# Decoder layer on one core: the delta-rule stage split into head, rest and late part, and the late part of one batch interleaved with the head of the next

**Profiler page.** One profiled execution on the slowest core, in us unless ns is written; L12 is line 12 of the kernel. 1 busy time (PEld: TensorE's weight loads), 2 busy tenths in 40 slices (PEclk: granted clock), 3 DMA queues, 4 the chain that ended last, 5 costly groups with the idle time before them and its releaser, 6 DMA issues. The chain is left out here.

```text
span 1598.2 us, 25750 instructions
## 1 busy us (share of the span) xinstructions
PE 1284.7 (80%) x9008; PEld 1039.2 (65%) x9008; DVE 1055.2 (66%) x2387; ACT 737.7 (46%) x1185; POOL 397.5 (25%) x303
## 2 busy tenths in 40 slices
PE   4886898688879778887888798788765299999992
PEld 3674776576567557755765675576443189999992
DVE  4976865895689378748856893785343256776764
ACT  1321765476365636554653556366467033333320
POOL 4203103331322241133113222411112112322223
PEclk8998999899899989998999899899777599999996
DMA  7100000000100000000001000000200114444314
GB/s 301 45 1 24 5 1 21 8 22 1 28 8 15 8 22 11 11 22 9 22 1 28 9 15 2 21 9 14 105 11 13 49 22 104 125 138 108 96 21 125
DMA packets 37827, 64.07 MB, mean 40 GB/s; under 512 B 8573, under 2 KB 27494, under 8 KB 34762
## 3 DMA queue, kind: packets, MB, share of 16 engines
q1 hardware_dynamic: 28250, 44.75, 8.5%
q0 software_dynamic: 9456, 17.71, 5.1%
HBM read 39.36 MB, written 22.09 MB: 38 GB/s over the span
## 5 line engine op out<-in xcount | busy, mean ns | idle before, releaser
L1285 DVE SCALAR_TENSOR_TENSOR acc<-vpad,msw,acc 128x256 f32<-128x256 f32 x736 | 326.9, 513 | 5.1
L1000 ACT ACTIVATE nhat<-bank 120x512 f32<-120x512 f32 x320 | 174.0, 601 | 68.6 <-PE bank L557 67.9
L557 PE MATMUL bank<-ixp,sel 97*120 97x256 bf16 x640 | 116.1, 298 | 62.5 <-ACT nhat L1000 49.3
L1107 ACT ACTIVATE nhat<-nhat 120x2048 f32<-120x2048 f32 x80 | 153.5, 1919 | 4.4
L557 PE MATMUL bank<-masks 128*128 128x512 bf16 x496 | 133.8, 409 | 23.0 <-DVE o L1392 15.0
L1000 ACT ACTIVATE W<-bank 128x512 f32<-128x512 f32 x168 | 95.7, 598 | 106.6 <-PE bank L557 61.4
L1783 POOL TENSOR_TENSOR prod<-gs,Qs 128x512 f32<-128x512 f32 x40 | 52.4, 1310 | 369.7 <-ACT gs L1000 248.4
L557 PE MATMUL bank<-w_part,hT_part 128*128 128x256 f32 x1152 | 140.1, 284 | 0.0
L557 PEld LDWEIGHTS bank<-w_part,hT_part 128*128 128x128 f32 x1152 | 138.7, 192 | 0.0
L557 PE MATMUL bank<-xeT_part,w_part 128*128 128x512 f32 (+1 forms) x768 | 137.2, 340 | 1.5 <-DVE xeT_part L1595 1.5
L557 PEld LDWEIGHTS bank<-ixp,sel 97*120 97x120 bf16 x640 | 74.9, 143 | 92.1 <-ACT nhat L1000 71.3
(11 more groups left out here) (257 smaller groups left out, 2540.2 us busy)
## 6 DMA issues: line engine op xcount, KB each, us to landing
w<-in_w SPq DMA_DIRECT2D x16, 1024.0 KB, 9.4
expert_in<-gs POOLq DMA_DIRECT2D x6, 1056.0 KB, 13.1
xe<-expert_in SPq DMA_DIRECT2D x8, 792.0 KB, 6.3
xT<-in_xT SPq DMA_DIRECT2D x8, 256.0 KB, 2.8
xT_fusion<-in_xT SPq DMA_DIRECT2D x8, 256.0 KB, 2.6
x_tok<-in_x_tok SPq DMA_DIRECT2D x8, 256.0 KB, 2.6
y_rows<-x SPq DMA_DIRECT2D x8, 256.0 KB, 3.6
fx<-y_rows SPq DMA_DIRECT2D x8, 256.0 KB, 5.1
```

What stands on the lines that cost most here:

```text
L557: return nc.tensor.matmul(o, lhsT, rhs, start=first, stop=last)
L1000: nc.scalar.activation(dst, view(bank), func, **kw).then_inc(was_read(ring, use), 1)
L1107: act.activation(nhat[half][:, :, :], nhat[half][:, :, :], ACT.Relu, scale=-1.0, bias=1.0).then_inc(sem["nhat"], 1)
L1285: ins = dve.scalar_tensor_tensor(dst, src, w, dst, ALU.mult, ALU.add)
```

**Timings so far.**

| | before |
|---|---|
| median of 3 runs | 1597.38 us (1596.78 to 1597.82) |
| profiled execution: time, span | 1600.05 us, 1598.2 us |
| busy TensorE (PE) | 1284.7 us, 80% |
| busy VectorE (DVE) | 1055.2 us, 66% |
| busy ScalarE (ACT) | 737.7 us, 46% |
| busy GpSimd (POOL) | 397.5 us, 25% |
| granted TensorE clock, mean | 0.91 |

**Computes.**

```python
q, k, v = (silu(short_conv(x @ W)) for W in (Wq, Wk, Wv))   # 4 taps, causal
beta = sigmoid(x @ Wb)
q, k = l2norm(q), l2norm(k)
attn = -(k * beta) @ k.T * strict_lower          # per head
# ... row by row: attn becomes the inverse of a unit triangular matrix
u, w = attn @ (v * beta), attn @ (k * beta)
# scan over chunks: u -= w @ S; o = q @ S + (q @ k.T * incl_lower) @ u; S += k.T @ u
ms = (concat(dwconv3(v), dwconv15(v), dwconv31(v)) @ kernel_mix) @ channel_mixer
gates = concat(x, mean|ms|, mean|delta|, mean|v|)
wts = softmax(gelu(gates @ fusion_w1 + b1) @ fusion_w2 + b2)
o = wts[0] * ms + wts[1] * delta + wts[2] * v
x1 = layernorm(x + (o * rsqrt(mean(o * o) + 1e-5) * o_norm_w) @ Wo)
```

**Change tried.** Stage A is cut into A1 (the head: sums to T8, the first eight products of the inverse), A2 (the rest, from W to the output o1) and L (the late part, from mix to norm). A step now runs A2 of batch i+1 first, and then L of batch i+1 and A1 of batch i+2 segment by segment in turns. L has a ring of its own on one PSUM bank, which it shares with F; A keeps two banks. The late buffers no longer lie in those of the inverse, and ScalarE copies v once more for L. F stands at places 4 to 16 of a step; the taps of a batch are divided: 70 beside L and A1, 28 beside A2 of the next step. `stream` issues its products for the first and the last batch alone; those ahead of gramT, T8T, T32T and TT are gone altogether. The F buffers pre, y and th shrink from three copies to one or two.

```diff
-LATE = ["u0", "S0", "u1", "o1", "mix", "ms", "statT", "hid", "logit", "fuse", "gate", "rms", "oT",
-        "attn", "norm"]
+HEAD = INVERSE.index("W")
 SEGMENTS = dict(
-    A=["sums", "k_tok", "k_chan"] + INVERSE + LATE,
+    A2=INVERSE[HEAD:] + ["u0", "S0", "u1", "o1"],
+    L=["mix", "ms", "statT", "hid", "logit", "fuse", "gate", "rms", "oT", "attn", "norm"],
+    A1=["sums", "k_tok", "k_chan"] + INVERSE[:HEAD],
...
-TAPS_AT = [3, 3, 3, 5, 3, 4, 4, 4, 4, 3, 4, 4, 5, 2, 4, 9, 4, 4, 4, 6, 2, 4, 0, 3, 4, 4]
+TAPS_HERE = [2, 2, 3, 2, 2, 2, 2, 2, 2, 2, 3, 2, 2]
+TAPS_NEXT = [3] * 14 + [4] * 7
...
 BESIDE = dict(
-    A=range(LAST), T=range(len(TAPS_AT)),
-    B=[0, 1, 2, 4, 6, 7, 8, 9, 10, 12, 12, 13, 14, 16, 17, 18, 19, 20, 21, 25, 26, 27, 27, 27,
-       28, 30, 32, 33, 34, 34, 35],
-    R=[2, 3, 4, 4, 6, 6, 6, 8, 9, 10, 11, 12, 13, 15, 17],
-    F=[22, 23, 25, 25, 26, 26, 28, 28, 29],
+    A2=range(16),
+    L=[16, 17, 20, 21, 24, 26, 28, 30, 32, 34, 36],
+    A1=[18, 19, 22, 23, 25, 27, 29, 31, 33, 35, 37],
+    T2=range(13), T1=range(17, 38),
+    B=[0, 1, 2, 3, 4, 5, 6, 8, 8, 9, 10, 11, 11, 13, 13, 14, 15, 16, 17, 19, 20, 21, 23, 24, 25,
+       27, 28, 29, 31, 32, 33],
+    R=[1, 2, 3, 3, 4, 5, 5, 7, 8, 9, 10, 11, 12, 13, 14],
+    F=[4, 5, 6, 7, 8, 13, 13, 14, 16],
 )
...
-        F = bank_ring(ctx, nc, "F", F_USES, psum[3:4])
-        A = bank_ring(ctx, nc, "A", A_USES, psum[0:3])
+        F = bank_ring(ctx, nc, "F", F_USES, psum[2:3])
+        L = bank_ring(ctx, nc, "L", L_USES, psum[2:3])
+        A = bank_ring(ctx, nc, "A", A_USES, psum[0:2])
...
-        y1 = W[0][0][:, :, :].rearrange("p (a h) t -> p a (h t)", a=2)
-        ms = W[0][2][:, :, :].rearrange("p (a h) t -> p a (h t)", a=2)
+        late = [sb(f"late{n}", [P, 2, T]) for n in range(2)]
+        y1 = late[0]
+        ms = sb("ms", [P, 2, T])
...
-        hdn = [W[n][1][:, :, :].rearrange("p (a h) t -> p a (h t)", a=2) for n in range(2)]
+        hdn = late
...
             def stream(ring, i, use, n):
 
+                if not (isinstance(i, int) and i in (0, B - 1)):
+                    return
...
             with pe.Fori(2, B - 2) as i:
-                run(A=stage_a(i + 1), B=stage_b(i), R=stage_r(i - 1), F=stage_f(i + 2))
-            run(A=stage_a(B - 1), B=stage_b(B - 2), R=stage_r(B - 3))
+                run(A2=stage_a2(i + 1), B=stage_b(i), R=stage_r(i - 1), F=stage_f(i + 2),
+                    L=stage_l(i + 1), A1=stage_a1(i + 2))
+            run(A2=stage_a2(B - 1), B=stage_b(B - 2), R=stage_r(B - 3), L=stage_l(B - 1))
...
             def stage_l(i):
                 yield "mix"
+                act.activation(vg[:, :, :], vt[:, :, :], ACT.Copy)
+                read_out(L, i, "mix", y1[:, :, :], halves)
```

More of the change, by code:

```diff
@@ L256, in decoder_layer @@
         xt_sb = sb("x_tok", [P, NC, D])
-        pre = sb("pre", [P, 3, 2, 3 + T])
-        y = sb("y", [P, 3, 2, T])
-        th = sb("th", [P, 3, 2, T])
+        pre = sb("pre", [P, 2, 3 + T])
+        y = sb("y", [P, 2, T])
+        th = sb("th", [P, 2, 2, T])
         qk = sb("qk", [P, 2, 2, T])
@@ L269, in decoder_layer @@
         vt = sb("vt", [P, NC, D])
+        vg = sb("v_gate", [P, NC, D])
         vb = sb("vb", [P, NC, D])
@@ L296, in decoder_layer @@
         wts = sb("wts", [P, NC * H, 3])
-        o1 = W[1][2][:, :, :].rearrange("p (a h) t -> p a (h t)", a=2)
+        o1 = late[1]
         o2 = sb("o2", [P, NC, D])
@@ L301, in decoder_layer @@
         rrms = sb("rrms", [P, NC * H])
-        oT = W[1][0][:, :, :].rearrange("p (a h) t -> p a (h t)", a=2)
+        oT = late[0]
         bns = sb("bns", [P, NC, 6])
@@ L627, in stage_f @@
                 pe.wait_ge(sem["xT_in"], total("xT_in", i, 16))
-                if not (isinstance(i, int) and i < 3):
-                    wait_read(R, pe, i - 3, "pos")
+                if not (isinstance(i, int) and i < 2):
+                    wait_read(L, pe, i - 2, "attn")
                 chan_product(F, i, "k_proj", wqkv_sb[:, 1, :, :], xT_sb)
@@ L634, in stage_f, with inverse_steps @@
                 chan_product(F, i, "q_proj", wqkv_sb[:, 0, :, :], xT_sb)
[L636 to L659, removed]
+            def inverse_steps(i):
                 def chunk(c):
@@ L711, in stage_a, with stage_a1, stage_a2 @@
                                                   [f"T32T{c}"])
-                waits = {"gramT": 8, "T8T": 5, "T32T": 5, "TT": 5}
-                for name in INVERSE:
-                    yield name
-                    if name in waits:
-                        stream(A, i, f"{name}0", waits[name])
+                return steps
+            def stage_a1(i):
+                yield "sums"
+                bank = take(A, pe, i, "sums")
+                stream(A, i, "sums", 4)
+                pe.wait_ge(sem["sq"], total("sq", i, 2))
+                for c in range(NC):
+                    for t in range(2):
+                        for hf in range(2):
+                            at = c * 8 + t * 4 + hf * 2
+                            mm(wide(bank, at, 2), sq[:, t, hf, c * P:(c + 1) * P],
+                               widened(headsel_sb[:, :]))
+                for c in range(NC):
+                    for k in range(2):
+                        last = mm(wide(bank, 16 + c * H, H), xT_sb[:, k, c * P:(c + 1) * P],
+                                  widened(wb_sb[:, k, :]), k == 0, k == 1)
+                last.then_inc(A["filled"], 1)
+                yield "k_tok"
+                turn_chans(A, i, "k_tok", qk[:, 1, :, :])
+                pe.wait_ge(sem["silu"], total("silu", i, 2))
+                turn_chans(A, i, "v_tok", vpad[:, :, PAD:])
+                yield "k_chan"
+                stream(A, i, "k_chan", 4)
+                turn_tiles(A, i, "k_chan", kn, "k_tok")
+                steps = inverse_steps(i)
+                for name in INVERSE[:HEAD]:
+                    yield name
+                    for c in range(NC):
+                        steps[name](c)
+            def stage_a2(i):
+                steps = inverse_steps(i)
+                for name in INVERSE[HEAD:]:
+                    yield name
                     for c in range(NC):
@@ L760, in stage_a, with stage_l @@
                 last.then_inc(A["filled"], 1)
+            def stage_l(i):
                 yield "mix"
@@ L766, in stage_a @@
                 pe.wait_ge(sem["taps"], total("taps", i, PER["taps"]))
-                bank = take(A, pe, i, "mix")
+                if not (isinstance(i, int) and i + 1 >= B):
+                    wait_read(F, pe, i + 1, "q_proj")
+                bank = take(L, pe, i, "mix")
                 for m in range(2):
@@ L772, in stage_a @@
                                   acc[:, j // 2, j % 2, :], k == 0, k == 2)
-                last.then_inc(A["filled"], 1)
+                last.then_inc(L["filled"], 1)
                 yield "ms"
-                token_product(A, i, "ms", y1, cmix_sb, "mix")
+                token_product(L, i, "ms", y1, cmix_sb, "mix")
                 yield "statT"
-                stream(A, i, "statT", 6)
+                stream(L, i, "statT", 6)
                 pe.wait_ge(sem["stat"], total("stat", i, 3))
-                bank = take(A, pe, i, "statT")
+                bank = take(L, pe, i, "statT")
                 for c in range(NC):
                     last = turn(bank[0:3 * H, c * P:(c + 1) * P], st[:, c, :])
-                last.then_inc(A["filled"], 1)
+                last.then_inc(L["filled"], 1)
                 yield "hid"
-                stream(A, i, "hid0", 6)
+                stream(L, i, "hid0", 6)
                 pe.wait_ge(sem["xTf_in"], total("xTf_in", i, 16))
                 for n in range(2):
-                    bank = take(A, pe, i, f"hid{n}", "statT")
+                    bank = take(L, pe, i, f"hid{n}", "statT")
                     for m in range(2):
@@ L794, in stage_a @@
                                   False, True)
-                    last.then_inc(A["filled"], 1)
+                    last.then_inc(L["filled"], 1)
                 yield "logit"
-                stream(A, i, "logit", 4)
-                bank = take(A, pe, i, "logit", "hid0", "hid1")
+                stream(L, i, "logit", 4)
+                bank = take(L, pe, i, "logit", "hid0", "hid1")
                 for c in range(NC):
@@ L803, in stage_a @@
                                   widened(fw2_sb[:, m, :]), m == 0, m == 3)
-                last.then_inc(A["filled"], 1)
+                last.then_inc(L["filled"], 1)
                 yield "oT"
-                stream(A, i, "oT", 12)
+                stream(L, i, "oT", 12)
                 pe.wait_ge(sem["on"], total("on", i, 1))
-                turn_tiles(A, i, "oT", o1)
+                turn_tiles(L, i, "oT", o1)
                 yield "attn"
-                stream(A, i, "attn", 3)
-                token_product(A, i, "attn", oT, wo_sb, "oT")
+                stream(L, i, "attn", 3)
+                token_product(L, i, "attn", oT, wo_sb, "oT")
```

(135 more changed lines are left out.)

55 lines of the change are left out of this document (30 added, 25 removed).

**After the run.** Run time went up by 4.6%.

The change makes the kernel slower: 1670.59 us median (1669.6 to 1671.47, 4 runs) against 1597.08 us, a ratio of 1.0465 (95% interval 1.0452 to 1.0478), 73.5 us more.

A forecast was written before the change was run, and what follows sets the result against it. Stage A's chain, not an engine, was taken to bound the 146.6 us step; VectorE would hold it at about 127 us. Seven steps times 20 us, less a quarter, save about 105 us: 1490 us predicted, 1430 to 1560 in 8 of 10 cases.

The forecast's parts named there:

- The late part leaves the chain: Stage A, last delta to x1: laid behind the next batch's head, at most 46 us leave the 146.6 us step.
- VectorE's 111 us of busy time: Per pipeline step: VectorE's work, scaled from a 130 us stretch, keeps the step from falling to 100 us.
- 127 us with waits: Per pipeline step: VectorE's work, in order and with waits left in it, holds the step at about 127 us.
- The quarter taken off the gain: Whole kernel: 140 us cut to about 105 us for fewer banks, shared L/F bank, short operations behind long ones, lower clock.
- 20 us saved per step: Pipeline loop: each step loses about 20 us; seven steps with such a pair give 140 us.
- The streams are 16 us of filler per step: TensorE, each step: stream products take 16 us as filler; without them about 106 us of real work remains.
- The way to the other side: TensorE in the loop: pauses without streams, clock towards half, 106 us of work becomes 150 us or more, 1640 us; slower 0.10.

**Why the prediction was wrong.**

**The main cause: to interleave the late part with the next head, the change puts the start of stage B and all of stage R beside A2, and A2 grows from 50 to 80 us.** The pair (L and A1 in turns) takes 77 us where late part and head took 98.6 us one after the other; these 22 us are less than A2 loses. In the old order 5 of R's 15 segments, 11 of B's 31 and 4 of F's 9 stood beside the stretch that is now A2; now all 15 of R's, the first 16 of B's and 8 of F's do, and every engine takes them in one row.

A2 stays at 77 to 82 us with the streams (the filler products on TensorE) put back (82 us), with late part and head one after the other (77.5 us), with no taps beside it (77.8 us) and with 92 of 98 taps left out altogether (77.8 us, where the old order takes 43.8 us). Cutting the ring to two banks in the old order leaves its 51 us as they are. What is left is the other stages, and the first and the last batch show them, because there some of them don't exist yet or any more. A2 of batches 0 (beside it only F), 1 (F and B) and 7 (B and R), in the new order and, below the dots, the same stretch in the old order without the streams of the middle batches (stretch, length, busy us and instructions of PE, PEld, DVE, ACT and POOL, granted clock, DMA share, GB/s):

```profile
69.10:107.90 38.80, 34.46 (x260) 31.92 (x260) 33.34 (x76) 13.53 (x26) 1.21 (x1) 0.96 0.00 1
172.10:234.60 62.50, 52.31 (x390) 45.51 (x392) 42.42 (x109) 36.35 (x59) 2.39 (x2) 0.90 0.05 14
1092.40:1160.70 68.30, 56.56 (x443) 48.10 (x446) 46.47 (x126) 37.67 (x62) 8.34 (x5) 0.87 0.05 14
...
62.60:102.00 39.40, 32.81 (x250) 30.28 (x250) 36.35 (x85) 12.20 (x23) 1.22 (x1) 0.96 0.02 5
176.30:219.60 43.30, 40.68 (x363) 35.26 (x362) 37.79 (x87) 31.54 (x53) 3.78 (x3) 1.00 0.00 1
1062.30:1109.80 47.50, 41.18 (x369) 36.36 (x368) 42.00 (x122) 30.01 (x51) 7.39 (x7) 0.96 0.05 18
```

With F alone beside it A2 is as short in the new order as in the old (38.8 and 39.4 us), so neither its two banks nor the smaller F buffers lengthen it by themselves. With B's start beside it and no R at all it is 19 us longer than in the old order (62.5 and 43.3 us); with R as well, in a middle batch, 29 us (80.2 and 51.2 us); with B and R but no F, 21 us (68.3 and 47.5 us). So most of the growth is there as soon as the start of B joins F, and R brings the rest; without F part of it goes again. The shares of single stages don't add up, as each has its waits in the rows of the others: moving the second half of R out of A2 took 7 us off A2 and cost 14 us in the pair.

Of the 29 us, 19 are TensorE's busy time (64.1 us for 471 products at a clock of 0.85, where the old order has 44.6 us for 384 at 0.97) and 10 its idle time (16.1 and 6.6 us). How much of the 19 us is the 87 products more and how much the lower clock isn't separated. TensorE's two longest waits in A2 are for the copy Tb, and show the rows at work:

```profile
640.87 2.79 PE L566 MATMUL bank<-Tb,W 128*128 128x128 f32 x16 [3.12 <-DVE Tb L1339]
...
677.14 3.78 PE L566 MATMUL bank<-Tb,W 128*128 128x128 f32 x16 [4.48 <-DVE Tb L1339]
```

The products that Tb is copied from are done at about 635 and 672 us. But VectorE has B's position arithmetic and taps ahead of the first copy (632.2 to 640.2 us), and R's norm statistics, F's convolution and taps ahead of the second (670.5 to 676.4 us). It is read from these rows, and not shown by a run of its own, which of these segments costs how much.

In sums, of the 73.5 us: leaving out the streams costs about 12 us (the old order without them takes 1608 us). All the rest of the change, with late part and head one after the other, costs 101 us more (1709 us), and the turns give 38 us back (1671 us). Along the kernel, in the profiled executions (1598.2 and 1669.5 us): 11 us are lost up to the end of A2 of batch 1, 49 us in the six steps from there to the end of the last A2, and 12 us behind it, where the change leaves the last late part and the last B and R as bare as before; why these 12 us are lost stays open, and so does what the single bank of L and F costs.

Point by point:

- *The late part leaves the chain, at most 46 us per step.* The pair did shrink, by 22 us, but the late part itself took longer in turns: its softmax stood 10.7 us behind masks and taps of the head on VectorE, and TensorE waited 14.6 us for its output with the head's products behind it. Moving the taps away from there gave 27 us in the whole kernel. One after the other in the new order, without the work that had stood beside them, the two parts need 82 us, so most of the 22 us comes from the work moved away; the turns themselves are worth 2 to 5 us per step.
- *The rest of the step stays as it is, and the step comes down to VectorE's 111 us of busy time, 127 us with waits.* This is the step that failed. Busy time of a whole step was taken for the floor that the order would reach, and nothing was charged for what the change moves beside A2, a stretch in which TensorE and VectorE were already busy for 91% (45.2 and 45.3 of 49.6 us). The quarter taken off the gain for fewer banks, the shared bank, short operations behind long ones and the clock didn't name it either; of these, fewer banks cost nothing in the old order. The term was 20 us saved per step; it measured 157.1 us against 148.2 us, 9 us lost. With 92 taps left out, and VectorE busy for 70 of 143 us, the new order was still slower than the old one by 85.5 us: VectorE did not bound it. (The 111 us were scaled up from a stretch that is no whole step; a whole step of the old order has 104.7 us.)
- *The streams are 16 us of filler per step whose absence makes room.* They do leave room, but it is used up: in the old order without them the matmul time of a step is 113 us where 121.4 - 16 = 105 us were, at a granted clock of 0.89 and not 0.94, while idle time and filler together fall from 148.2 - 105 = 43 us to 37 us. The net over the kernel is 12 us slower.
- *The way to the other side: TensorE pauses, the clock drops, 1640 us.* The side was right, but not for the reason given; that 1640 us lies near the measured 1670.59 us is luck. The clock did fall, from 0.94 to 0.85 in a step, but the old order without streams has the same matmul time per step (113.25 us, against 112.22 us), and streams put back into the new order cost 55 us, with the clock at 0.86. The loss between the two orders is idle time, 36.8 us against 44.9 us per step.

The clock shows after the longest wait, in TensorE's timeline of the new order; three times four transpositions of one shape:

```profile
603.40 1.11 PE L569 MATMUL bank<-masks,late 128*128 128x128 f32 x4 [14.56 <-DVE late L1445]
...
605.16 1.06 PE L569 MATMUL bank<-masks,gT 128*128 128x128 f32 x4
...
608.68 0.60 PE L569 MATMUL bank<-masks,gT 128*128 128x128 f32 x4
```

They take 1.11 and 1.06 us behind the pause, at the lower of the clock's two levels (granted 0.50 from 603.4 to 606.0 us, 1.2 GHz), and 0.60 us when it is back (1.00 from 608.7 to 613.0 us, 2.4 GHz). The Trainium skill (TensorE: Matmul & The Clock Gate, Why this matters for your kernels) advises against leaving TensorE idle between bursts of matmuls, so that throughput doesn't drop; these rows agree. By that advice alone the streams put back should have helped; in the new order they left TensorE idle for 43 us of a step (45 us without them) and cost 55 us, and there the measurement decides.

**What to carry to other kernels.**

Before two parts of a chain are overlapped, list what stood beside each of them and where it goes: the stretch that receives it pays, and one in which two engines are busy for 91% has no waits left to give. In in-order queues each chain waits in the rows of the others, so a floor made of busy time per step is not what the order will reach (127 us expected, 157 us measured), and a chain moved elsewhere can cost more there than it frees (14 us against 7 us). The first and the last iterations of a software pipeline lack some stages: the same stretch compared there shows, in a trace that is already at hand, what each stage beside it costs. If a change touches fillers and order at once, measure each alone: fillers that pay in one order (12 us) can cost in another (55 us).

**What was not expected of the hardware.**

Here VectorE's operations on two SBUF inputs got longer while GpSimd ran operations of its own. Three taps took 3.76 us from 583.54, 1.25 us each, where one takes 0.48 us (median of 736). GpSimd's row of that time:

```profile
582.47 1.73 POOL L1819 TENSOR_TENSOR XT<-XT,masks 128x512 f32<-128x512 f32 x1
584.28 1.34 POOL L1822 TENSOR_TENSOR XT<-XT,masks 128x512 f32<-128x512 f32 x1
585.57 1.46 POOL L1848 TENSOR_TENSOR prod<-gs,Qs 128x512 f32<-128x512 f32 x1
```

It costs little here: VectorE's busy time per step goes from 104.8 us in the old order without streams to 110.6 us, so the new order can have added at most 6 us of it. The Trainium skill (SBUF — State Buffer, Who interferes with whom) says that a VectorE instruction with two SBUF inputs contends with a GpSimd instruction that reads SBUF, and that the order of issue decides which one is blocked; the rows agree, with about one tap to each of GpSimd's operations.
